# GpSimd waits for layer 1's normalised rows before its next work, in a two-layer recurrent transformer kernel

## The chip, the cores and the metric

One Trainium2 chip, one core. The metric is the device time of one launch in microseconds, the median of 3 runs: 2194.01 us before (2192.8 to 2201.23).

## The reference

Two layers over x of shape 16 x 512 x 128 in float32, one batch element after another. Each normalises its input and adds attention times a gate. What the change touches is the second normalisation.

```python
xn = _layernorm(x, axis=-1)           # (x - m) / sqrt(v + 1e-5)
s = _L0_attn_ref(xn, ...)             # 16 heads of 64, one shared key/value head, a null key, causal
g = _silu(_L0_ffn_ref(xn, ...))       # 128 -> 384 -> 128, gated
x = x + s * g
xn = _layernorm(x, axis=-1)           # layer 1: the rows that the change waits for
s = _L1_attn_ref(xn, ...)             # 16 heads of 8, causal
g = _silu(_L1_ffn_ref(xn, ...))
x = x + s * g
```

## The kernel before

Each batch element is handled whole: its 512 rows lie as 4 tiles of 128 partitions by 128 columns. One list of steps gives the order for every engine; each engine walks it and takes its own part of each step. In the middle of the run layer 1 of element i - 1 is interleaved with layer 0 of element i (in the code's own count both belong to one pass of the list), so the steps `ln.1` and `nx.1` stand between score and softmax steps of layer 0. In `ln`, VectorE makes means and variances, and GpSimd the reciprocal deviations (`rstd`) with a power. In `nx`, VectorE makes the normalised rows `xn`, four instructions of 128x128; in `xt`, TensorE transposes them. For layer 0's attention GpSimd also clears the masked triangles of the probabilities (`affine_select`, counted by `selected`, which TensorE waits for before the value product) and adds the probabilities of the key blocks into `key_sum` (`keys_added`, which TensorE waits for before the sums). Between `ln.1` and `nx.1` the list has the steps `up.2 sm.0.4.2 sm.0.5.1` and four probability steps of heads 0 and 1.

Of the kernel before, what the change touches and what calls it, by code (L numbers as in the profile page):

```python
# [165 lines left out]
class Flow:  # L166
# [39 lines left out]
    def drained(self, i, *name):  # L206
        return self.bank_drained[self._plan(i, name)[0]]
# [9 lines left out]
    def after(self, i, *name):  # L217

        return self._plan(i, name)[1] + 2
# [12 lines left out]
def two_layers(nc, x_d, res_d, stg_d, st2_d, wout_d, wg_d, wu_d, wd_d, out_d):  # L232
    with ExitStack() as ctx:
# [70 lines left out]
        def counting(name, per, step=1, base=0):  # L304

            s = sem(name)
            counts[s.name] = per, step, base
            return s

        def count(i, s, n):  # L310

            per, step, base = counts[s.name]
            return (i * per + n + base) * step
# [9 lines left out]
        xn_made = counting("xn0_made", 1), counting("xn1_made", 1)  # L323
# [86 lines left out]
        @block.gpsimd  # L410
        def _(pool):
            ones = v1[:, :, 0:H * (D1 + 1)].rearrange("p n (h c) -> p n h c", h=H)[:, :, :, D1]
            for b in range(8):
                pool.sem_inc(bank_drained[b], 1)
            pool.sem_inc(out_stored, 16)
            nc.gpsimd.memset(half_neg[:], -0.5).then_inc(setup_g, 1)
            nc.gpsimd.memset(k_rest[:].bitcast(F32), 0.0).then_inc(setup_g, 1)
            nc.gpsimd.memset(q_max[:].bitcast(F32), 0.0).then_inc(setup_g, 1)

            def constants():  # L420

                pool.wait_ge(setup_g, 3)
                pool.wait_ge(rstd_made[0], 1)
                nc.gpsimd.memset(k_rest[D0:D0 + 2, 0, :].bitcast(F32), -1.0).then_inc(setup_g, 1)
                pool.wait_ge(setup_g, 4)
                nc.gpsimd.memset(k_rest[0:2, 1, :].bitcast(F32), -1.0).then_inc(setup_g, 1)
                pool.wait_ge(setup_g, 5)
                nc.gpsimd.memset(rt_in[:], 0.0).then_inc(setup_g, 1)
                nc.gpsimd.memset(v1[:], 0.0).then_inc(setup_g, 1)
                pool.wait_ge(setup_g, 7)  # L430
                nc.gpsimd.memset(ones, 1.0).then_inc(setup_g, 1)

            def rstd_of(i, layer):
                pool.wait_ge(var_made[layer], count(i, var_made[layer], 1))
                nc.gpsimd.tensor_tensor(rstd[:], var_e[:], half_neg[:], ALU.pow).then_inc(rstd_made[layer], 1)

            def diagonals(pr, u):

                first = pr[:, :, 0:1024].rearrange("p h (n c) -> p h n c", n=2)[:, :, :, 0:P]
                second = pr[:, :, 768:1280].rearrange("p h (n c) -> p h n c", n=2)[:, :, :, P:2 * P]  # L440
                return first if u == 1 else second

            def causal(pr):

                for j in range(2):
                    last = nc.gpsimd.affine_select(pr[:, j], pr[:, j], [[0, 2], [1, P]], ALU.is_ge, 0.0, base=0, channel_multiplier=-1)  # L446
                return last

            def add_keys(i, h):

                pr, total = probs[0][:, (h - 1) % GH:h % GH + 1, :], key_sum[:, (h - 1) % (2 * GH):h % (2 * GH) + 1, :]
                if h % GH == 1 and (i >= 1 or h >= 2 * GH):
                    pool.wait_ge(probs_used, count(i, probs_used, h // GH - 1))
                pool.wait_ge(selected, count(i, selected, h + 1))
                for n, (kb, wide) in enumerate(((1, 384), (2, 256), (3, 128))):
                    at = KOFF[kb]
                    if n >= 1:
                        pool.wait_ge(keys_added, count(i, keys_added, 3 * (h // 2) + n))
                    nc.gpsimd.tensor_tensor(total[:, :, 384 - wide:384], (pr[:, :, P:T] if n == 0 else total[:, :, 384 - wide:384]),  # L459
                                            pr[:, :, at:at + wide], ALU.add).then_inc(keys_added, 1)  # L460

            for stp, i in flow.order:
                bank, filled, drained = flow.at(i)
                kind = stp[0]
                if kind == "ln":
                    if stp[1] == 0 and i == 0:
                        pool.wait_ge(setup_g, 1)
                    rstd_of(i, stp[1])
                    if stp[1] == 0 and i == 0:
                        constants()  # L470
                elif kind == "max" and stp[1] == 0:
                    g = stp[2]
                    name = ("sm", 0, GH * g + GH - 1, 2)
                    pool.wait_ge(drained(*name), after(i, *name))
                    if g == 0 and i >= 1:
                        pool.wait_ge(p_null_made, count(i - 1, p_null_made, NG))
                    rm = rowmax[0][:, GH * (g % 2):GH * (g % 2) + GH, :].rearrange("p (a b) n -> p b a n", a=2)
                    for b in range(2):
                        h = GH * g + 2 * b
                        last = nc.gpsimd.tensor_tensor(p_arg[:, h:h + 2, :], s_null[:, h:h + 2, :], rm[:, b], ALU.subtract)  # L480
                    last.then_inc(p_arg_made, 1)
                elif kind == "st" and stp[1] == 0 and stp[2] % 2 == 1 and stp[3] >= 1:
                    h, u = stp[2:]
                    pool.wait_ge(drained(stp), after(i, stp))
                    causal(diagonals(probs[0][:, (h - 1) % GH:h % GH + 1, :], u)).then_inc(selected, 1)
                    if u == 2:
                        add_keys(i, h)
# [817 lines left out]
```

## Time and profile before

| | |
|---|---|
| time, median of 3 | 2194.01 us |
| profiled execution: its time, its span | 2192.73 us, 2191.0 us |
| mean granted TensorE clock | 0.992 |
| TensorE busy | 2096.0 us (96%) |
| VectorE busy | 1687.5 us (77%) |
| ScalarE busy | 1238.2 us (57%) |
| GpSimd busy | 752.2 us (34%) |
| chain that ended last, by engine | PE 74%, DVE 13%, issue 5%, ACT 4% |
| in it, the normalised rows (DVE xn L727) | 2% |

Busy shares are means over the whole span. The chain is followed back from the last instruction, at each step to what released it. PE is TensorE, DVE is VectorE, ACT is ScalarE, POOL is GpSimd; L727 is line 727 of the kernel.

### The profile page before, as it was taken

The numbers are of one execution on the slowest core, as the hardware profiler recorded it, in microseconds if no ns is written. First come the engines' busy times: TensorE is split into PE (matmuls) and PEld (weight loads), VectorE is DVE, ScalarE is ACT, GpSimd is POOL, SyncE is SP. The second block draws the span as 40 slices with busy tenths as digits, with TensorE's granted clock in tenths as the row PEclk, the third lists the DMA queues.
The fourth block names the chain that finished last, engine by engine and source line by source line (L and its number), as shares of the span: only waits on it lengthen the run. The fifth ranks groups of instructions, "written<-read, shape, count | busy, mean of one in ns | idle before, by whom it ended". The sixth has DMA issues, their size and how long they took to land.

```text
span 2191.0 us, 45802 instructions
## 1 busy us (share of the span) xinstructions
PE 2096.0 (96%) x15502; PEld 1386.2 (63%) x15502; DVE 1687.5 (77%) x5875; ACT 1238.2 (57%) x2562; POOL 752.2 (34%) x1068
## 2 busy tenths in 40 slices
PE   6999999999999999999999999999999999999988
PEld 4676665757566676666757566676665757566554
DVE  7597786868778697786978878697786978878554
ACT  2546466574646646466574656646466574656634
POOL 4624243351424424243351424424243351424300
PEclk9999999999999999999999999999999999999988
DMA  5221212102121121222202121121212102121000
GB/s 161 64 57 27 70 45 62 41 19 71 39 65 42 27 71 27 64 51 52 50 20 71 38 65 41 29 71 27 68 46 56 47 20 71 38 60 46 7 11 7
DMA packets 86025, 106.52 MB, mean 49 GB/s; under 512 B 13728, under 2 KB 44192, under 8 KB 85664
## 3 DMA queue, kind: packets, MB, share of 16 engines
q1 hardware_dynamic: 84176, 101.31, 18.9%
q8 instruction: 125, 2.05, 0.4%
q10 hardware_dynamic: 1616, 2.28, 0.3%
q14 instruction: 108, 0.88, 0.1%
HBM read 13.36 MB, written 4.19 MB: 8 GB/s over the span
## 4 chain that ended last, share of the span: by engine, by line
PE 74%; DVE 13%; issue 5%; ACT 4%; SPq 2%; DMA 2%; DVEq 0%; POOL 0%; ACTq 0%; PEldq 0%; POOLq 0%
PE bank L1077 12%; PE bank L1026 7%; PE bank L991 7%; PE bank L1179 6%; PE bank L1027 6%; PE bank L1129 5%; PE bank L1004 4%; PE bank L1041 3%; DVE bank L785 3%; PE bank L910 3%; PE bank L912 2%; PE bank L911 2%; PE bank L1062 2%; DVE xn L727 2%; PE bank L1091 2%
## 5 line engine op out<-in xcount | busy, mean ns | idle before, releaser
L785 DVE CUSTOM_DVE_ANT_0 bank<-bank,res,s_null 128x384 f32<-128x384 f32 (+3 forms) x1024 | 519.2, 552 | 48.1 <-PE bank L991 42.6
L785 DVE CUSTOM_DVE_ANT_0 bank<-bank,res 128x512 f32<-128x512 f32 (+3 forms) x1024 | 469.2, 526 | 64.3 <-PE bank L1004 62.7
L555 ACT ACTIVATE probs<-bank 128x384 f32<-128x384 f32 (+1 forms) x768 | 366.0, 532 | 193.1 <-PE bank L1027 190.6
L567 ACT ACTIVATE probs<-bank 128x384 f32<-128x384 f32 (+1 forms) x768 | 340.2, 536 | 93.2 <-PE bank L1041 91.3
L446 POOL TENSOR_SCALAR_AFFINE_SELECT probs<-probs 128x256 f32<-128x256 f32 x512 | 196.0, 411 | 550.0 <-ACT probs L555 550.0
L1026 PE MATMUL bank<-q_two,k_lead 128*128 128x256 f32 (+2 forms) x1024 | 331.3, 339 | 3.1 <-DMA q_max<-max_t 1.3
L1077 PE MATMUL bank<-probs,v 128*64 128x512 f32 (+3 forms) x2048 | 328.4, 444 | 1.9 <-POOL probs L446 1.7
L991 PE MATMUL bank<-k_lead,q_two 128*128 128x256 f32 (+2 forms) x1024 | 293.8, 355 | 22.1 <-DMA q_max<-q_max 5.3
L1027 PE MATMUL bank<-q_max,k_rest 128*128 128x256 f32 (+2 forms) x1024 | 312.1, 323 | 0.0
L785 DVE DVE_READ_ACCUMULATOR2_ANT rowmax<- 128x1 f32 x2048 | 289.0, 141 | 0.3
L459 POOL TENSOR_TENSOR key_sum<-key_sum,probs 128x512 f32<-128x512 f32 (+1 forms) x256 | 257.6, 1006 | 20.1
L1077 PEld LDWEIGHTS bank<-probs,v 128*64 128x64 f32 x2048 | 125.7, 136 | 195.5 <-issue 185.2
L459 POOL TENSOR_TENSOR key_sum<-probs 128x768 f32<-128x768 f32 x128 | 235.7, 1841 | 14.7
L991 PEld LDWEIGHTS bank<-k_lead,q_two 128*128 128x128 f32 x1024 | 175.4, 190 | 99.2 <-issue 40.0
L1026 PEld LDWEIGHTS bank<-q_two,k_lead 128*128 128x128 f32 x1024 | 192.5, 188 | 44.0 <-DVE rowmax L785 11.7
L480 POOL TENSOR_TENSOR p_arg<-s_null,rowmax 128x8 f32<-128x8 f32 x128 | 24.2, 211 | 514.3 <-DVE rowmax L785 512.7
L1027 PEld LDWEIGHTS bank<-q_max,k_rest 128*128 128x128 f32 x1024 | 193.0, 188 | 8.0
L493 ACT ACTIVATE o<-bank 128x512 f32<-128x512 f32 x192 | 117.0, 610 | 134.1 <-PE bank L1179 100.3
L756 DVE TENSOR_TENSOR q_rest<-bank,q_max 128x512 fp32r<-128x512 f32 x128 | 88.1, 688 | 124.8 <-ACT q_max L493 121.5
L1179 PE MATMUL bank<-probs,v 128*32 128x512 f32 (+3 forms) x2048 | 157.7, 437 | 2.8 <-ACT probs L567 2.8
L529 ACT ACTIVATE cut<-bank,res 128x512 fp32r<-128x512 f32 x128 | 100.0, 782 | 78.8 <-DVE q_st L764 59.1
L1129 PE MATMUL bank<-wout,o 128*128 128x128 f32 x1024 | 143.5, 276 | 0.0
(152 smaller groups left out, 3208.9 us busy)
## 6 DMA issues: line engine op xcount, KB each, us to landing
q_two<-q_max SPq DMA_DIRECT2D x256, 128.0 KB, 2.3
q_two<-q_rest SPq DMA_DIRECT2D x256, 128.0 KB, 2.3
q_max<-q_max SPq DMA_DIRECT2D x128, 128.0 KB, 2.3
x_t<-x_dram SPq DMA_DIRECT2D x32, 256.0 KB, 3.1
q_max<-max_t SPq DMA_DIRECT2D x256, 4.0 KB
out<-x_t SPq DMA_DIRECT2D x16, 256.0 KB, 2.5
q_st<-max_t SPq DMA_DIRECT2D x128, 8.0 KB
probs<-stg_dram SPq DMA_DIRECT2D x1, 1536.0 KB, 12.3
```

The costliest lines, as they stand in the source:

```text
L446: last = nc.gpsimd.affine_select(pr[:, j], pr[:, j], [[0, 2], [1, P]], ALU.is_ge, 0.0, base=0, channel_multiplier=-1)
L459: nc.gpsimd.tensor_tensor(total[:, :, 384 - wide:384], (pr[:, :, P:T] if n == 0 else total[:, :, 384 - wide:384]), pr[:, :, at:at + wide], ...
L493: return nc.scalar.activation(out, in_, ACT.Copy)
L555: nc.scalar.activation(probs[0][:, h % GH, a:b], ps[:, 0:b - a], ACT.Exp, scale=float(D0) ** -0.5).then_inc(drained(stp), 1)
L567: nc.scalar.activation(probs[1][:, j, a:b], ps[:, 0:b - a], ACT.Exp, scale=float(D1) ** -0.5).then_inc(drained(name), 1)
L785: last = v.tensor_tensor_reduce(ps[:, at:at + w], ps[:, at:at + w], R("maskq")[:, T - w:T], 1.0, s_null[:, h, qb:qb + 1] if layer == 0 els ...
L991: last = mm(ps[:, at:at + w], q_two[:, slot(h), P * qb:P * qb + P], k_lead[:, 0:w], start=True, stop=True)
L1026: mm(ps[:, o], k_lead[:, ks], queries(q_two[:, slot(h)], qs), start=True, stop=False)
L1027: last = mm(ps[:, o], k_rest[:, h % 2, ks], queries(q_max[:, slot(h)], qs), start=False, stop=True)
L1077: last = mm(ps[D0 * c:D0 * c + D0, P * kb:T], v0[:, kb, :], pr, start=kb == 0, stop=kb == 2, skip_group_check=True)
L1129: last = mm(ps[:, c], o0[:, p, c], wout[:, p, :], start=p == 0 and n == 0, stop=False, skip_group_check=True)
L1179: last = mm(ps[32 * j:32 * j + 32, P * kb:T], v1[:, kb, at:at + 32], pr, start=kb == 0, stop=kb == 2, skip_group_check=True)
```

## The change

After GpSimd has issued layer 1's reciprocal deviations for an element, it waits until VectorE has finished all four tiles of that layer's normalised rows, and only then goes on to its next step. Nothing is computed differently and no other engine's program is altered.

```diff
                 if kind == "ln":
                     if stp[1] == 0 and i == 0:
                         pool.wait_ge(setup_g, 1)
                     rstd_of(i, stp[1])
+                    if stp[1] == 1:
+                        pool.wait_ge(xn_made[1], count(i, xn_made[1], 1))
                     if stp[1] == 0 and i == 0:
                         constants()
```

## Rows read from the trace of the kernel before

**Rows 1.** Timeline 394 to 422 us: start, length, engine, line, operation, [idle before, releaser].

```profile
397.59 1.02 POOL L435 TENSOR_TENSOR rstd<-var_e,half_neg 128x4 f32<-128x4 f32 x1 [9.42 <-DVE var_e L714]
...
398.58 1.49 POOL L446 TENSOR_SCALAR_AFFINE_SELECT probs<-probs 128x256 f32<-128x256 f32 x4
...
399.24 2.91 DVE L727 TENSOR_SCALAR xn<-x_t,mv,rstd 128x128 f32<-128x128 f32 x4
...
400.22 1.85 POOL L459 TENSOR_TENSOR key_sum<-probs 128x768 f32<-128x768 f32 x1
...
402.21 0.66 PE L934 MATMUL bank<-res,xn 128*128 128x128 f32 x4 [1.35 <-DVE xn L727]
...
408.81 1.30 PE L1077 MATMUL bank<-probs,v 128*64 128x512 f32 x8
```

**Rows 2.** Timeline of VectorE, 2095 to 2112 us, the last element's layer 1.

```profile
2107.64 1.12 DVE L727 TENSOR_SCALAR xn<-x_t,mv,rstd 128x128 f32<-128x128 f32 x4 [1.14 <-POOL rstd L435]
```

**Rows 3.** Users of xn, whole run: who waited for it (us, times).

```profile
  PE bank L934: 31.7, 16
```

## The prediction

> TensorE bounds the middle of the run, and once for each element it stands still for layer 1's normalised rows: 1.35 us before the transposes at 402.21 us [rows 1]. Those rows come late because the four VectorE instructions that make them take 2.91 us from 399.24 us, while GpSimd is at work beside them: four selects until about 400.1, then a key addition from 400.22 to 402.07 us, after which the rows end almost at once [rows 1]. In the last element's layer 1, where GpSimd has nothing to do, the same four take 1.12 us [rows 2]. I read this as VectorE being held up by GpSimd, mostly by the long addition.
>
> The change keeps GpSimd idle until the rows are made. They should then take about 1.1 to 1.3 us and end near 400.5 us, before TensorE comes free at 402.21 - 1.35 = 400.86 us. So the whole wait goes. VectorE also gets about 1.7 us back, so it should be able to keep up. The price is on GpSimd: selects and additions start at about 400.5 and not at 398.58 us, 1.9 us later. The value product that needs the selects starts at 408.81 us [rows 1], the selects would be done near 402, so this price is off the path.
>
> The sum: 15 elements overlap with layer 0's work, 15 x 1.35 = 20 us. The total of TensorE's waits for xn, 31.7 us in 16 [rows 3], also holds the very first one at the start of the run, which stays; it allows slightly more than 20 us. A little may be given back where another wait ends last soon after. I take 19 us off: 2175 us.
>
> The strongest way to the other side: the delayed additions, now near 402.3 to 406.2 us, hold up other VectorE instructions or reach GpSimd's next selects in elements that are timed less kindly, and TensorE waits for those; at 1 us more than is gained in each of 15 elements the time would be 2209 us.
>
> Predicted 2175 us, range 2169 to 2190. Chances: faster by over 0.5% 0.74, within 0.5% 0.20, slower by over 0.5% 0.06.

## The result

| | before | after |
|---|---|---|
| time, median | 2194.9 us (2192.8 to 2201.23, 4 runs) | 2169.56 us (2169.09 to 2170.62, 4 runs) |
| ratio to before, 95% interval | | 0.9875 [0.9855, 0.9895] |
| profiled execution: time, span | 2192.73 us, 2191.0 us | 2169.93 us, 2168.2 us |
| mean granted TensorE clock | 0.992 | 0.991 |
| VectorE busy | 1687.5 us | 1660.3 us |
| TensorE busy | 2096.0 us | 2093.0 us |
| GpSimd busy | 752.2 us | 752.6 us |

The kernel is faster by 25.3 us in the medians; by the ratio it is 1.25%, 27 us of 2194.9, and the interval runs from 1.05% to 1.45%. The kernel before varies more from run to run than the changed one: in the 14 runs of it that belong to the experiments it took 2192.29 to 2207.59 us, median 2196.87, which is 27.3 us above the changed kernel. The two extra lines move every later line of VectorE's and TensorE's parts down by two: L727 is now L729, L934 is L936, L1077 is L1079.

The timeline of the changed kernel for the same element as [rows 1] (start, length, engine, line, operation, idle before it and what ended that):

```profile
395.32 1.02 POOL L435 TENSOR_TENSOR rstd<-var_e,half_neg 128x4 f32<-128x4 f32 x1 [9.40 <-DVE var_e L716]
...
396.98 1.11 DVE L729 TENSOR_SCALAR xn<-x_t,mv,rstd 128x128 f32<-128x128 f32 x4
...
397.94 0.64 PE L993 MATMUL bank<-k_lead,q_two 128*128 128x256 f32 x3
...
398.16 1.49 POOL L446 TENSOR_SCALAR_AFFINE_SELECT probs<-probs 128x256 f32<-128x256 f32 x4 [1.82 <-DVE xn L729]
...
398.42 0.60 PE L936 MATMUL bank<-res,xn 128*128 128x128 f32 x4
...
399.80 1.82 POOL L459 TENSOR_TENSOR key_sum<-probs 128x768 f32<-128x768 f32 x1
...
401.70 2.13 POOL L459 TENSOR_TENSOR key_sum<-key_sum,probs 128x512 f32<-128x512 f32 x2
...
404.95 1.30 PE L1079 MATMUL bank<-probs,v 128*64 128x512 f32 x8
```

Three things are to be seen. The four normalising instructions take 1.11 us where they took 2.91 (1.11 or 1.12 us in all 15 elements whose layer 1 runs beside layer 0). The transposes on TensorE (L936) carry no bracket any more: they follow the matmuls before them without a stop. And GpSimd now shows a new wait of 1.82 us for the rows, after which its selects are done near 399.7 us, over 5 us before the value product (L1079) that needs them.

Over the whole run, the view of what waited for the tile xn in the changed kernel (us, times) shows what became of TensorE's waits in [rows 3]:

```profile
  ACT xf L495: 29.7, 17
  POOL probs L446: 27.8, 15
...
  PE bank L936: 10.2, 1
```

One wait of TensorE is left, the one at the start of the run, and 15 waits of GpSimd are new, 27.8 us in all. ScalarE, which copies what TensorE has transposed, is listed with 29.7 us where it was 55.2 us before. GpSimd is idle for most of the run, and this idle time costs nothing. VectorE's busy time fell by 27.2 us, which is the 15 elements times 2.91 - 1.11 = 1.8 us.

The period can be followed too. From the start of the reciprocal deviations of layer 1 to that of layer 0's that come next there are 14 stretches. They took 76.7 to 78.3 us before, median 76.9, and take 75.1 to 76.0 us now, median 75.2; the shortest, nearly half of them, went from 76.7 to 75.1 us. The other part of the period, mostly 54.3 us, is unchanged. So the gain lies in the first part, and it is 1.6 us in most elements.

### The profile page after: what moved, and what is told of

It is laid out like the page before. It is cut to its first block, busy times and chain, and to the rows that moved or that the text cites. A ratio compares the mean times of both kernels' runs of the same rounds, so it can differ in the third digit from the quotient of the medians.

```text
span 2168.2 us, 45818 instructions
## 1 busy us (share of the span) xinstructions
PE 2093.0 (97%) x15502; PEld 1385.3 (64%) x15502; DVE 1660.3 (77%) x5875; ACT 1238.1 (57%) x2562; POOL 752.6 (35%) x1068
## 4 chain that ended last, share of the span: by engine, by line
PE 75%; DVE 11%; ACT 5%; issue 5%; SPq 3%; DMA 2%; DVEq 0%; POOL 0%; ACTq 0%; PEldq 0%; POOLq 0%
PE bank L1079 12%; PE bank L1028 8%; PE bank L993 7%; PE bank L1029 6%; PE bank L1181 6%; PE bank L1131 5%; PE bank L1006 3%; PE bank L1043 3%; PE bank L912 3%; DVE bank L787 3%; PE bank L914 2%; PE bank L913 2%; PE bank L1064 2%; ACT probs L569 2%; PE bank L1093 2%
## 5 line engine op out<-in xcount | busy, mean ns | idle before, releaser
L1079 PE MATMUL bank<-probs,v 128*64 128x512 f32 (+3 forms) x2048 | 328.4, 444 | 1.8 <-POOL probs L446 1.7
L1079 PEld LDWEIGHTS bank<-probs,v 128*64 128x64 f32 x2048 | 125.8, 136 | 195.5 <-issue 185.2
```

Source lines behind the costliest of these rows:

```text
L1079: last = mm(ps[D0 * c:D0 * c + D0, P * kb:T], v0[:, kb, :], pr, start=kb == 0, stop=kb == 2, skip_group_check=True)
```

## What held VectorE up in the kernel before

The timeline merges the four instructions. The view of that one line in narrow windows keeps them apart (count: shortest/median/longest in ns, first and last start). For the kernel before, windows 399.5 to 399.9 and 400.15 to 400.5 us, each with the instruction that was still running at the window's start:

```profile
L727 DVE TENSOR_SCALAR xn<-x_t,mv,rstd x2: 440/492/543, 399.2 to 399.7; 128x128 f32<-128x128 f32 x2
L727 DVE TENSOR_SCALAR xn<-x_t,mv,rstd x2: 332/1081/1830, 400.1 to 400.3; 128x128 f32<-128x128 f32 x2
```

The first two, beside the selects, took 543 and 440 ns; the third 332 ns; the fourth started at 400.3 us and took 1830 ns, so it ended at about 402.1 us, with GpSimd's long key addition (400.22 + 1.85 = 402.07 us) [rows 1]. It was held for the rest of one GpSimd instruction and not slowed in proportion. The Trainium skill, page "SBUF — State Buffer", section "Who interferes with whom", says this of VectorE in a 2-port mode and of a pair of SBUF ports that it shares with GpSimd: whichever issues first has the pair for its whole instruction and the other blocks. VectorE's times above agree with that. GpSimd's show no hold: its four selects take 1.49 us and the addition 1.85 and 1.82 us, with the rows beside them and without.

In 14 of the 15 elements the rows took 2.88 to 2.91 us. In the other one they began 664.11 - 663.09 = 1.02 us after the selects and not 0.66 us, and two of the four instructions were held, for 1830 and 1419 ns:

```profile
663.09 1.49 POOL L446 TENSOR_SCALAR_AFFINE_SELECT probs<-probs 128x256 f32<-128x256 f32 x4
...
664.11 3.89 DVE L727 TENSOR_SCALAR xn<-x_t,mv,rstd 128x128 f32<-128x128 f32 x4
...
668.06 0.65 PE L934 MATMUL bank<-res,xn 128*128 128x128 f32 x4 [2.69 <-DVE xn L727]
```

The rival was that the gain comes from elsewhere: GpSimd's selects and key additions run later after the change, and might have stopped disturbing something else. Four kernels were run to tell these apart.

## Experiments

### Only the key additions wait

```diff
+                if h == 1 and i >= 1:
+                    pool.wait_ge(xn_made[1], count(i - 1, xn_made[1], 1))
                 for n, (kb, wide) in enumerate(((1, 384), (2, 256), (3, 128))):
```

(in `add_keys`, after the wait for `selected`; the wait behind `rstd_of` is not there. The ratios of the experiments are to the kernel before, median 2196.87 us in 14 runs.)

> The kernel before, but GpSimd waits for layer 1's normalised rows only ahead of the first key addition of each element; its four selects run beside the rows as before. If the long key addition is what holds VectorE up: the four normalising instructions take about 1.5 to 1.8 us instead of 2.91 (two of them 440 and 543 ns beside the selects, two near 335 ns), TensorE's 1.35 us wait goes to under 0.2 us, and the time is 2169 to 2174 us. If the selects hold it up as much: the rows stay over 2.2 us, TensorE still waits about 1 us, and the time is 2182 to 2190 us.

Measured: 2173.41 us, ratio 0.9889 [0.9858, 0.992]. Its timeline:

```profile
396.32 1.49 POOL L446 TENSOR_SCALAR_AFFINE_SELECT probs<-probs 128x256 f32<-128x256 f32 x4
396.99 1.41 DVE L729 TENSOR_SCALAR xn<-x_t,mv,rstd 128x128 f32<-128x128 f32 x4
398.45 0.66 PE L936 MATMUL bank<-res,xn 128*128 128x128 f32 x4
398.57 1.83 POOL L461 TENSOR_TENSOR key_sum<-probs 128x768 f32<-128x768 f32 x1 [0.76 <-DVE xn L729]
```

Beside the selects the rows take 1.41 us, 0.3 more than with GpSimd at rest and a little less than the 1.5 to 1.8 us expected, and they still end before TensorE comes for them. Keeping the key additions away is enough for nearly the whole gain; the selects are short (four in 1.49 us) and VectorE gets in between them.

### A useless addition beside the rows

```diff
                     rstd_of(i, stp[1])
+                    if stp[1] == 1 and i < B - 1:
+                        nc.gpsimd.tensor_tensor(q1_st[:], res[:, 0:1024].rearrange("p (a n) -> p a n", a=2),
+                                                res[:, 1024:2048].rearrange("p (a n) -> p a n", a=2), ALU.add).then_inc(extra_made, 1)
                     if stp[1] == 1:
                         pool.wait_ge(xn_made[1], count(i, xn_made[1], 1))
```

(VectorE waits for `extra_made` before it writes that tile in `prep1`, 6 us after the end of the addition in the element below and 3 us after it in the next experiment.)

> The changed kernel, and in each element but the last GpSimd makes one addition of two constant 128x1024 regions between the reciprocal deviations and the wait; its sum goes to an idle tile that is overwritten before use, so the results stay. Estimate from the 128x768 addition of 1.84 us: about 2.45 us long, beside the normalised rows. If it is GpSimd's work beside those four instructions that costs the time: one of them is held for about 1.5 us or more, TensorE waits again 1 to 1.8 us per element, and the time is 2183 to 2195 us. If the gain comes from something else, such as that GpSimd's selects and key additions now run later: the time stays at 2168 to 2173 us, since they run later still.

Measured: 2189.91 us, ratio 0.9966 [0.9951, 0.9981].

```profile
400.56 2.40 POOL L471 TENSOR_TENSOR q_st<-res 128x1024 fp32r<-128x1024 f32 x1
401.23 2.58 DVE L733 TENSOR_SCALAR xn<-x_t,mv,rstd 128x128 f32<-128x128 f32 x4
403.86 0.66 PE L942 MATMUL bank<-res,xn 128*128 128x128 f32 x4 [1.04 <-DVE xn L733]
403.88 1.49 POOL L447 TENSOR_SCALAR_AFFINE_SELECT probs<-probs 128x256 f32<-128x256 f32 x4 [0.93 <-DVE xn L733]
```

The first of the four instructions took 1814 ns, from 401.23 to 403.04 us, and the addition ended at 402.96 us; the others took about 333 ns. TensorE waits again, 1.04 us, although selects and key additions run still later than in the changed kernel: the selects start 4.31 us after the reciprocal deviations, and 2.84 us in the changed kernel. The rival would have had the gain stay. What comes back is 20 us of the 25 to 27, with a wait of 1.04 us where it was 1.35 us.

### The same addition behind the rows

```diff
                     if stp[1] == 1:
                         pool.wait_ge(xn_made[1], count(i, xn_made[1], 1))
+                    if stp[1] == 1 and i < B - 1:
+                        nc.gpsimd.tensor_tensor(q1_st[:], ...).then_inc(extra_made, 1)
```

> The same addition of constants, but behind the wait for the normalised rows, ahead of GpSimd's next step. The same work for GpSimd in all, with the selects and key additions delayed by about 2.45 us more. If only the overlap with the normalised rows matters: these take about 1.11 us as in the changed kernel and the time is 2168 to 2174 us, over 10 us below the run with the addition beside the rows. If GpSimd's added work or delay as such costs time: it comes near that run, 2180 us or more.

Measured: 2171.43 us, ratio 0.9883 [0.9851, 0.9915].

```profile
398.05 1.12 DVE L733 TENSOR_SCALAR xn<-x_t,mv,rstd 128x128 f32<-128x128 f32 x4
399.25 2.38 POOL L473 TENSOR_TENSOR q_st<-res 128x1024 fp32r<-128x1024 f32 x1 [2.79 <-DVE xn L733]
399.62 0.60 PE L942 MATMUL bank<-res,xn 128*128 128x128 f32 x4
401.58 1.49 POOL L447 TENSOR_SCALAR_AFFINE_SELECT probs<-probs 128x256 f32<-128x256 f32 x4
...
405.14 2.08 POOL L460 TENSOR_TENSOR key_sum<-key_sum,probs 128x512 f32<-128x512 f32 x2
406.15 1.30 PE L1085 MATMUL bank<-probs,v 128*64 128x512 f32 x8
```

The same instruction in another place: 2189.91 - 2171.43 = 18.5 us between the two runs, and this one is within 2 us of the changed kernel. The selects end near 403.1 us and the product that needs them starts at 406.15 us, so even with 2.4 us more of delay GpSimd is on time.

### The rows in a form with one SBUF input

GpSimd is as in the kernel before, with no new wait; VectorE's instructions are others, with the same results. The diff is shortened. Not shown is that the PSUM bank `out0` is now released behind the rows and no longer behind the addition that ends layer 0.

```diff
-                        last = v.tensor_scalar(xn[:, n, :], ..., mv[:, n, 0:1], rstd[:, n:n + 1], ALU.subtract, ALU.mult)
+                    in_psum = bank("out0")[:, 0:NB]                      # layer 1 alone
+                    v.tensor_copy(in_psum, rstd[:]).then_inc(dve_chain[1], 1)
+                    dve.wait_ge(dve_chain[1], next(chained[1]))
+                        last = v.scalar_tensor_tensor(xn[:, n, :], x1_t[:, n, :], mv[:, n, 0:1],
+                                                      in_psum[:, n:n + 1].broadcast_to([P, D]), ALU.subtract, ALU.mult)
+                    dve.wait_ge(xn_made[1], count(i, xn_made[1], 1))
+                    dve.sem_inc(drained("out0"), 1)
```

> The kernel before, GpSimd unchanged and with no new wait; VectorE makes layer 1's normalised rows by another form with the same results: it copies the 128x4 reciprocal deviations into an idle PSUM region and then runs four scalar_tensor_tensor of 128x128 that read the rows from SBUF and the deviation, broadcast, from PSUM. If it is the form of the tensor_scalar, from SBUF to SBUF, that GpSimd's work holds up: none of the four takes over 400 ns although selects and the key addition run beside them, copy and rows together take 1.2 to 1.7 us, and the time is 2168 to 2178 us. If any VectorE instruction that reads and writes SBUF is slowed beside the key addition: they take 2.5 us or more in sum and the time stays at 2188 to 2196 us.

Measured: 2182.02 us (2175.42 to 2184.53), ratio 0.9918 [0.9886, 0.995]. The view of the new line, and then the timeline:

```profile
L732 DVE SCALAR_TENSOR_TENSOR xn<-x_t,mv,bank x64: 340/342/350, 137.2 to 2092.4; 128x128 f32<-128x128 f32 x64
```

```profile
395.15 1.02 POOL L435 TENSOR_TENSOR rstd<-var_e,half_neg 128x4 f32<-128x4 f32 x1 [9.41 <-DVE var_e L714]
...
396.81 0.21 DVE L728 COPY bank<-rstd 128x4 f32<-128x4 f32 x1
397.05 1.12 DVE L732 SCALAR_TENSOR_TENSOR xn<-x_t,mv,bank 128x128 f32<-128x128 f32 x4
397.77 1.83 POOL L459 TENSOR_TENSOR key_sum<-probs 128x768 f32<-128x768 f32 x1
398.25 0.65 PE L945 MATMUL bank<-res,xn 128*128 128x128 f32 x4
398.48 0.63 DVE L796 CUSTOM_DVE_ANT_0 bank<-bank,res,s_null 128x384 f32<-128x384 f32 x1 [0.30 <-DVE xn L732]
...
401.10 0.68 DVE L744 TENSOR_TENSOR x_rest<-bank,x_lead 128x512 fp32r<-128x512 f32 x1
401.84 0.50 PE L921 MATMUL bank<-x_lead,qk_lead 128*128 128x512 f32 x1 [0.15 <-DVE x_rest L744]
```

In each of the 15 elements the key addition starts 0.7 us after the rows do, while they take 1.12 us, and none of the 64 instructions of layer 1 took over 350 ns. So it is the form that is open to being held: the tensor_scalar from SBUF to SBUF is, the scalar_tensor_tensor with its second tensor in PSUM isn't. Operation and place of the operand were changed together, so the run doesn't tell which of the two does it. The same section of the Trainium skill's "SBUF — State Buffer" says that a VectorE instruction with at most one SBUF input, outside the 2-port modes, does not contend with GpSimd, and that tensor_scalar can enter a 2-port mode. The run agrees with the first; that the tensor_scalar was in such a mode is not shown, only that it was held.

The mechanism held but my time was missed, 2182.02 us against 2168 to 2178. The copy (0.21 us) and the drain behind the rows (0.30 us idle) are VectorE's own time: `x_rest` starts 401.10 - 395.15 = 5.95 us after the reciprocal deviations, against 5.30 us in the changed kernel, and TensorE stops 0.15 us for it. The part of the period is mostly 75.6 us, 0.5 us more than after the change: 15 x 0.5 = 7.5 us of the 12.5. The rest lies in the last element and comes from the new place of the bank's release. There TensorE runs spare matmuls (step `warm`) that first wait for that bank, and so for the rows:

```profile
2091.57 1.12 DVE L732 SCALAR_TENSOR_TENSOR xn<-x_t,mv,bank 128x128 f32<-128x128 f32 x4
2092.81 6.11 PE L959 MATMUL bank<-x_lead,wq_lead 128*128 128x512 f32 x18 [5.66 <-DVEq L740]
...
2098.76 0.60 PE L945 MATMUL bank<-res,xn 128*128 128x128 f32 x4
```

The transposes start 2098.76 - 2092.69 = 6.1 us after the rows end. In the changed kernel the same 18 matmuls are nearly through by then, and it is 0.5 us. So this costs 5.6 us once, and 7.5 + 5.6 = 13.1 us covers the 12.5.

## Why the prediction was right about the cause and wrong about the size

**The main cause.** VectorE's four instructions that make layer 1's normalised rows were held up by GpSimd's work beside them, above all by one key addition of 1.85 us. TensorE stood still for these rows once in each of 15 elements. With GpSimd at rest they take 1.11 us and not 2.91, TensorE goes on without a stop, and most elements became 1.6 us shorter. A useless addition put back beside the rows brought the time from 2169.56 to 2189.91 us; the same addition just behind them left it at 2171.43 us.

**Right: what holds the rows up.** The prediction named GpSimd's work, mostly the long addition, from the row of the last element, where the same instructions took 1.12 us without it. With the wait put ahead of the key additions alone, and the selects left beside the rows, the kernel took 2173.41 us, within 4 us of the change.

**Right: the whole wait goes.** The rows were to end 0.3 to 0.4 us before TensorE comes for them. They do so, at 398.09 us with the transposes from 398.42 us, and TensorE's waits for the rows fell from 31.7 us in 16 to 10.2 us in 1, the one at the start.

**Right: GpSimd's delay is off the path.** Its selects and additions start later and are still on time; delayed by another 2.4 us (the run with the addition behind the rows), they cost 2 us in all at most (2171.43 against 2169.56 us).

**Wrong: the size of the sum, "15 x 1.35 = 20 us", with 1 us given back.** 19 us was forecast and 25.3 us measured. By the ratio it is 27 us: 0.9875 of the 2194.01 us from which the forecast started is 2166.6 us, just under the range of 2169 to 2190. The term of 1.35 us per element was too small, it should have been 1.6, and two more things went the same way:

- The 1.35 us that the trace lists as TensorE's idle time before the transposes counts from the modelled end of the matmul before. A stream that isn't stopped doesn't wait for that end: in the changed kernel the transposes start 398.42 - 397.94 = 0.48 us after the start of the three matmuls ahead of them, which are listed with 0.64 us. Measured from the same event, the start of the reciprocal deviations, the transposes came 402.21 - 397.59 = 4.62 us later before and 398.42 - 395.32 = 3.10 us later after. That is 1.52 us, and by the start of the value product it is 1.59 us (11.22 against 9.63), the 1.6 us of the period. 15 x 1.6 = 24 us.
- One element of the 15 had waited 2.69 us and not 1.35, because two of its row instructions were held and not one (the rows took 3.89 us). Its part of the period became 2.8 us shorter, from 78.3 to 75.5 us. The total of the waits showed it: 31.7 us less the first one, 10.0 us, leaves 21.7 us, and the prediction read this as only "slightly more than 20".
- No wait close behind took anything back: the value product, 9.6 us after the deviations, still has the full 1.59 us. VectorE, the engine that would have had to follow, gained 1.8 us in the same place, more than TensorE did. Taking 1 us off had no row behind it.

In sum, 14 x 1.6 + 2.8 = 25.2 us, beside 25.3 us in the medians. The two profiled executions differ by only 22.8 us: the stretches with the rows are 25.6 us shorter in sum, and the rest of the run is 2.8 us longer, at most 0.9 us in one place. Why is not known.

**The other side.** The delayed additions were to hold up other VectorE instructions. In the element of the timeline they did not, and the next selects there wait 1.62 us for ScalarE's probabilities before they start, so GpSimd is not late for them. Of VectorE's instructions in that stretch, the scans of the scores, `q_rest` and `x_rest` keep their lengths beside GpSimd's selects and additions (0.62, 0.69 and 0.69 us). Each of them works on a PSUM operand, as does the form that was not held up when it made the rows.

## What to carry to other kernels

When one instruction on VectorE takes several times its usual length, look at what GpSimd runs at that moment and whether both end together; if a critical engine waits for that instruction, a wait that keeps a mostly idle GpSimd away for 2 us can be worth more than it costs, as it was here. Put the wait ahead of GpSimd's longest instruction; short ones let VectorE in between. And size such a gain by the distance between the starts of two events on the critical engine, in the stopped and in an unstopped element, since the idle time that is listed leaves out what pipelining would have overlapped.

## What was not expected of the hardware

The tensor_scalar from SBUF to SBUF, the form that can be held up, was not faster here than the scalar_tensor_tensor with one operand in PSUM: four of 128x128 took 1.11 us and 1.12 us, and single ones 333 to 352 ns with nothing in their way and 340 to 350 ns, most of these beside GpSimd's work. At this size the form exposed to GpSimd buys nothing.

Layer 0's normalised rows are held up too, in the changed kernel as well: one instruction takes up to 1435 ns (count of the instructions of both layers; those of layer 1 take at most 352 ns):

```profile
L729 DVE TENSOR_SCALAR xn<-x_t,mv,rstd x128: 333/352/1435, 8.7 to 2084.8; 128x128 f32<-128x128 f32 x128
```

TensorE is listed as waiting for normalised rows only once, at the start of the run, so these hold-ups in layer 0 cost nothing that the profile shows. The same hold-up, where nobody waits for its end, is no loss to chase.
